# Weighted one-hots of a graph layer: from VectorE's comparison to ScalarE's exponential of a distance

## The edit

Before, VectorE makes the plain one-hots of a chunk in one comparison, and ScalarE scales them with the weight, the exponential of the shifted score. After, ScalarE makes the distance |row - source| of each edge and row, and then the weighted one-hot as exp(shifted score - 200 x distance): the weight where the distance is 0, and zero elsewhere. The score is shifted by an Identity in place of the Exp. The source numbers of the edges are kept as f32 instead of bf16, and GpSimd's iota for the comparison is gone. The transposed one-hots stay with VectorE.

```
+APART = 200.0
...
-        lo = sb(lists, "src_in_block", [PARTS, NTS], bf16)
+        lo = sb(lists, "src_in_block", [PARTS, NTS], f32)
...
-        oh = sb(lists, "src_onehots", [PARTS, 2, QUADS_PER_CHUNK, PARTS, QUAD], bf16)
+        off = sb(lists, "src_distances", [PARTS, 2, QUAD, PARTS], bf16)
...
         def gpsimd_lists(e):
-            e.iota(row1c[:, :, :], [[1, PARTS], [0, QUAD]], base=1, channel_multiplier=0, allow_small_or_imprecise_dtypes=True)
...
                 q = step - 2
                 if 0 <= q < limit:
-                    c = q // QUADS_PER_CHUNK
                     e.wait_ge(scored, q + 1)
-                    e.activation(wexp[:, q % 3, :], score[:, q * QUAD:(q + 1) * QUAD], ACT.Exp, bias=NSHIFT).then_inc(weights_made, 1)
-                    e.wait_ge(weights_made, q + 1)
-                    e.wait_ge(onehots_made, c + 1)
+                    e.activation(shifted[:, q % 3, :], score[:, q * QUAD:(q + 1) * QUAD], ACT.Identity, bias=NSHIFT).then_inc(scores_shifted, 1)
+                    e.wait_ge(scores_shifted, q + 1)
+                    e.wait_ge(distances_made, q + 1)
                     if q >= 3:
                         e.wait_ge(totalled, q - 2)
                     for j in range(QUAD):
-                        made = e.activation(ohw[:, q % 3, j, :], oh[:, c % 2, q % QUADS_PER_CHUNK, :, j], ACT.Copy, scale=wexp[:, q % 3, j:j + 1])
+                        made = e.activation(ohw[:, q % 3, j, :], off[:, q % 2, j, :], ACT.Exp, bias=shifted[:, q % 3, j:j + 1], scale=-APART)
                     made.then_inc(weighted, 1)
+                q = step - 1
+                if 0 <= q < limit:
+                    if q >= 2:
+                        e.wait_ge(weighted, q - 1)
+                    for j in range(QUAD):
+                        t = q * QUAD + j
+                        made = e.activation(off[:, q % 2, j, :], row1[:, :], ACT.Abs, bias=lo[:, t:t + 1], scale=-1.0)
+                    made.then_inc(distances_made, 1)
...
-        def onehots(e, c):
-            if c >= 2:
-                e.wait_ge(weighted, (c - 1) * QUADS_PER_CHUNK)
-            e.tensor_tensor(oh[:, c % 2, :, :, :], lo[:, c * CHUNK:(c + 1) * CHUNK].rearrange("p (q a j) -> p q a j", a=1, j=QUAD)
-                            .to_broadcast([PARTS, QUADS_PER_CHUNK, PARTS, QUAD]),
-                            row1c[:, :, :].rearrange("p (a n) j -> p a n j", a=1).to_broadcast([PARTS, QUADS_PER_CHUNK, PARTS, QUAD]),
-                            ALU.is_equal).then_inc(onehots_made, 1)
...
                     if q % QUADS_PER_CHUNK == 1:
                         turned_onehots(e, c)
-                    elif q % QUADS_PER_CHUNK == 3:
-                        onehots(e, c)
```

More of the change, by code:

```diff
@@ L882, in gnn_program @@
         ephi = sb(lists, "e_times_phi", [PARTS, 2, QUAD, A], f32)
-        wexp = sb(lists, "edge_weight", [PARTS, 3, QUAD], f32)
-        row1c = sb(lists, "row_1_to_128_quad", [PARTS, PARTS, QUAD], bf16)
+        shifted = sb(lists, "score_less_shift", [PARTS, 3, QUAD], f32)
         part0 = sb(lists, "partition_number_from_0", [PARTS, 1], f32)
@@ L985, in gnn_program @@
         sums_cleared_vector = sem("sums_cleared_vector")
-        onehots_made, onehots_T_made = sem("src_onehots_made"), sem("src_onehots_T_made")
+        distances_made, onehots_T_made = sem("src_distances_made"), sem("src_onehots_T_made")
         query_summed = sem("query_summed")
         queried, added_qk, tanh_made = sem("queried"), sem("added_qk"), sem("tanh_made")
-        times_phi, scored, weights_made, weighted = sem("times_phi"), sem("scored"), sem("weights_made"), sem("weighted")
+        times_phi, scored, scores_shifted, weighted = sem("times_phi"), sem("scored"), sem("scores_shifted"), sem("weighted")
         totalled, accumulated = sem("totalled"), sem("accumulated")
@@ L994, in gnn_program @@
         leave = {k: sem(f"pass_next_{k}") for k in ENGINES if k != "sync"}
-        pass_sems = [*gathered, *rows_by_sync, *lows_loaded, sums_cleared_vector, onehots_made, onehots_T_made, query_summed, queried, added_qk, tanh_made,
-                     times_phi, scored, weights_made, weighted, totalled, accumulated, row_max, core_max, shift_made, eps_made, *steps_over.values()]
+        pass_sems = [*gathered, *rows_by_sync, *lows_loaded, sums_cleared_vector, distances_made, onehots_T_made, query_summed, queried, added_qk, tanh_made,
+                     times_phi, scored, scores_shifted, weighted, totalled, accumulated, row_max, core_max, shift_made, eps_made, *steps_over.values()]
         QK, SM = [[bank[0], bank[1]], [bank[2], bank[3]]], [bank[4], bank[5], bank[6], bank[7]]
@@ L1163, in vector_steps @@
                     turned_onehots(e, step // QUADS_PER_CHUNK)
-                    onehots(e, step // QUADS_PER_CHUNK)
                 if step < 3:
```

## The program it belongs to

```
# X: 12500 x 128; src, dst: 412500 edges (Wq, Wk: 128 x 64; Wphi: 64)
q = (X @ Wq)[src]
k = (X @ Wk)[dst]
e = tanh(q + k)
scores = e @ Wphi
scores = scores - max(scores)
exp_scores = exp(scores)
denom = segment_sum(exp_scores, src)
alpha = exp_scores / (denom[src] + 1e-09)
msg = alpha[:, None] * ((X @ Wy_w + Wy_b)[dst] + e @ We)
out = layernorm(X + segment_sum(msg, src))
```

## Baseline

| | us |
|---|---|
| Median of 3 runs | 5711.25 |
| The profiled execution's own time | 5706.26 |
| Its span | 5704.5 |
| PE busy | 3760.1 (66%) |
| DVE (VectorE) busy | 4435.4 (78%) |
| ACT (ScalarE) busy | 2749.4 (48%) |
| POOL (GpSimd) busy | 3596.8 (63%) |

### One profiled run, no edit

How to read it: one execution, slowest core, us unless ns; L and a number is a source line. 1 busy time by engine, 2 the same in 40 slices (tenths; PEclk the granted TensorE clock), 3 DMA queues, 4 the chain that set the end, 5 groups by cost and what they waited for, 6 DMA issues and landing times. The chain is left out here.

```text
span 5704.5 us, 88097 instructions
## 1 busy us (share of the span) xinstructions
PE 3760.1 (66%) x19333; PEld 2769.8 (49%) x19333; DVE 4435.4 (78%) x9850; ACT 2749.4 (48%) x10900; POOL 3596.8 (63%) x3540
## 2 busy tenths in 40 slices
PE   7799999993555555555555555555555566565556
PEld 6555555553444444444444444444444444444446
DVE  7688888886777777777777777777777777777777
ACT  3688888882333343333333333333333333343346
POOL 1033323335777777777777777777777777777771
PEclk9866666666676677767776767676777766766778
DMA  2200000003333333333333333333333333333334
GB/s 84 69 5 4 4 4 4 4 4 94 103 103 104 103 102 104 103 103 100 101 102 102 105 102 104 103 103 102 103 100 105 99 105 102 103 102 102 102 96 106
DMA packets 283763, 477.87 MB, mean 84 GB/s; under 512 B 94209, under 2 KB 203363, under 8 KB 282984
## 3 DMA queue, kind: packets, MB, share of 16 engines
q0 software_dynamic: 165184, 324.30, 22.3%
q1 hardware_dynamic: 100262, 142.95, 7.4%
q10 hardware_dynamic: 17794, 4.91, 0.4%
HBM read 456.43 MB, written 20.60 MB: 84 GB/s over the span
## 5 line engine op out<-in xcount | busy, mean ns | idle before, releaser
L1086 POOL DMA_INDIRECT gathered<-table,dst_rows x3276 | 3258.3, 995 | 1032.3 <-issue 973.0
L1120 PE MATMUL bank<-gathered,weighted_onehots 128*128 128x193 f32 x6592 | 1952.2, 462 | 1554.8 <-DVE block_sums L1207 1548.3
L1120 PEld LDWEIGHTS bank<-gathered,weighted_onehots 128*128 128x128 f32 x6592 | 1609.6, 271 | 1765.0 <-issue 1045.0
L1207 DVE TENSOR_TENSOR block_sums<-block_sums,bank 128x193 f32 x3296 | 1168.1, 354 | 523.0 <-issue 112.3
L1129 ACT ACTIVATE gathered<-gathered 128x256 f32<-128x256 f32 x824 | 346.3, 420 | 2289.5 <-DVE gathered L1177 2289.5
L1173 DVE TENSOR_REDUCE gathered<-bank 128x128 f32<-128x384 f32 x1648 | 839.6, 552 | 406.5 <-DMA gathered<-table,dst_rows 395.5
L1140 ACT ACTIVATE weighted_onehots<-src_onehots,edge_weight 128x128 f32<-128x128 bf16 x3296 | 1072.8, 396 | 26.9
L817 ACT ACTIVATE places_past_far<-bank,stat 128x98 bf16<-128x98 f32 x2727 | 884.7, 400 | 128.3 <-DVE place_col L800 85.8
L859 POOL DMA_INDIRECT sorted_list<-sorted_groups,unit_destinations x248 | 317.5, 1280 | 812.9 <-DVE sorted_groups L787 749.0
L1109 PE MATMUL bank<-q_parts,src_onehots_T 128*128 x3296 | 623.2, 323 | 265.5 <-DVE gathered L1177 231.8
L817 ACT ACTIVATION_READ_ACCUMULATOR places_past_far<-bank,stat 128x1 f32 x2727 | 704.8, 265 | 0.0
(11 more groups left out here) (183 smaller groups left out, 2179.2 us busy)
## 6 DMA issues: line engine op xcount, KB each, us to landing
src_in_block_rows<-src_in_block_list SPq DMA_DIRECT2D x206, 512.0 KB
gathered<-table,dst_rows POOLq DMA_INDIRECT x3276
gathered<-table SPq DMA_DIRECT2D x2560, 0.8 KB
table<-in_x SPq DMA_DIRECT2D x4, 1562.5 KB
x_in<-in_x SPq DMA_DIRECT2D x24, 256.0 KB, 2.8
x_again<-in_x SPq DMA_DIRECT2D x48, 128.0 KB, 2.3
out<-out_rows SPq DMA_DIRECT2D x48, 128.0 KB, 1.9
sorted_list<-sorted_groups,unit_destinations POOLq DMA_INDIRECT x248, 2.5
```

The costliest lines, as they stand in the source:

```text
L1086: e.indirect_dma_start(slot[:, r, j, 0:ROW], None, table, bass.IndirectOffsetOnAxis(ap=gidx[:, t:t + 1].bitcast(u32), axis=0)).then_inc(ga ...
L1120: made = e.matmul(SM[q % 2 * 2 + j // 2][:, o:o + SUMS], ohw[:, q % 3, j, :], slot[:, r, j, A:SLOT], start=True, stop=True)
L1207: e.tensor_tensor(sums[:, bass.ds(b, SUMS)], sums[:, bass.ds(b, SUMS)], SM[q % 2 * 2 + j // 2][:, o:o + SUMS], ALU.add).then_inc(accumulat ...
```

## On the chip

The kernel now needs 1.7% less time.

The kernel after the change takes 5616.41 us (median of 8 runs, 5606.87 to 5632.99), beside 5713.11 us of the kernel before in the same runs: ratio 0.9833, 95% interval 0.9815 to 0.985. It is 96.7 us faster; forecast were 112 us.

A forecast was written before the change was run, and what follows sets the result against it. GpSimd's gathers and their issue were taken to bound the kernel. Removing the plain comparison's slowing saves about 125 us, less 10 to 15 for the transposed comparison: 5711 - 112 = 5599 us, 8 in 10 between 5565 and 5655.

The forecast's parts named there:

- What bounds the kernel: Main part: GpSimd's 3276 gathers take 3258.3 us, plus 1032.3 us idle, 973.0 of it issue; together 4290.6 of 5704.5 us.
- ScalarE's new work is free: ScalarE before its tanh: 3296 added distances, 1.3 us for a quad, fit into 2.8 us of idle time.
- The size: Whole kernel: 112 us off, from 5711 to 5599 us, by gathers no longer slowed beside the plain comparison.
- 0.6 us for each of 206 comparisons: Gathers starting beside VectorE's plain comparison: average cost from ten read in the timeline, about 125 us in all.
- the shorter transposed comparison at new phases: VectorE's comparison for the transposed one-hots, about 0.75 us, stays; with phases moved it may take 10 to 15 us more.
- the long gather as ending just past the comparison: GpSimd gather starting 0.09 us after VectorE's plain comparison: takes 1.94 us and ends just past it.
- My first theory after the result: VectorE's plain comparison: only its bf16 form holds up gathers; from f32, the kernel before would take 5600 to 5650 us.

## Review

### Why the prediction was right, and its reason only half

**The main cause.** VectorE's plain comparison held up GpSimd's gathers, and the gathers set the time. Without it the gathers take 95.7 us less (3258.3 to 3162.6 us) and the kernel 96.7 us less (5713.11 to 5616.41 us). With the comparison put back on the changed kernel (and the scores kept in a smaller ring, to make room), the gathers took 3264.9 us again and the kernel 5718.16 us. No run shows another source of the gain.

**What bounds the kernel: right.** The prediction read the gaps ahead of GpSimd's gathers as issue, not as waits, and so took 3276 gathers of 946 ns and the gap of about 0.3 us as the pace. In every run the gap's sum is 1031.5 to 1040.2 us, and the kernel's time follows what the gathers take above 946 ns (the times come from three groups of runs, in which the kernel before took 5713, 5724 and 5709 us):

| Kernel | above 946 ns, us | time, us | VectorE busy, us |
|---|---|---|---|
| after the change | 63.5 | 5616.41 | 4216.6 |
| with a one-input sum of 2.28 us added | 83.7 | 5633.68 | 4637.3 |
| before the change | 159.2 | 5713.11 | 4435.4 |
| after, bf16 comparison back (1.22 us) | 165.8 | 5718.16 | 4438.5 |
| before, comparison from f32 (2.28 us) | 384.0 | 5936.94 | 4657.1 |
| after, f32 comparison back (2.28 us) | 389.7 | 5941.01 | 4659.2 |

From the first row to the last the second column grows by 326.2 us and the third by 324.6 us. VectorE's load does not order the times.

**ScalarE's new work is free: right.** The prediction fitted 1.3 us per quad of distances into ScalarE's idle 2.8 us. Its idle time ahead of the tanh fell from 2289.5 to 1252.4 us, and with the comparison back the changed kernel is as fast as the kernel before (0.9989, 0.997 to 1.0008), although ScalarE does the additional 1039.5 us in it.

**The size: 15 us too much.** The terms were 0.6 us for each of 206 comparisons, from ten of them, less about 13 us for the shorter transposed comparison at new phases. Measured over all, the plain comparison's share was 114.9 us, or 0.56 us each, not 125; the transposed comparison's grew by 16.8 us (32.2 to 49.0), nearly all of it on gathers that started during it (19.1 to 34.6), and the rest by 2.4. So 114.9 - 16.8 - 2.4 = 95.7 us against 112. A sample of ten from a spread of 0 to 1.0 us was the weaker part; that the phases would move and give something back was in the sum, a few us too small.

**What was still unexplained.** The prediction did not say why the comparison holds a gather. It also read the long gather as ending just past the comparison; by its own two rows that gather ends 0.81 us past it (4016.96 + 1.94 = 4018.90 beside 4016.87 + 1.22 = 4018.09), almost as long as a whole gather. The terms of the sum are durations of gathers, and do not depend on this reading. My first theory after the result, that the bf16 form does it and an f32 form would not, was wrong by some 300 us: the f32 comparison, 2.28 us instead of 1.22, took the kernel before to 5937 us where 5600 to 5650 were expected. It is not VectorE's load either: a sum of one input, as long, left the kernel at 5634 us, and of 357 gathers that started during it, with over 0.2 us of it left, none took over 1.0 us. What is left for the plain comparison is that it reads both operands from SBUF. The sum also differs in writing only 16 elements per partition, so the output could be the cause by that run alone; but VectorE's short operations in the trace of the kernel after the change speak against it. Of the 66 products of two SBUF inputs (e_times_phi, 0.42 us) that started before a gather and lasted over 0.2 us into it, 48 came with a gather over 1.0 us, and the other 18 had started less than 0.03 us before it; of 448 additions to block_sums at that place, which write SBUF but read one operand from PSUM, none did. The timeline of the kernel after the change shows one of each:

```profile
1674.99 0.42 DVE L1181 TENSOR_TENSOR e_times_phi<-gathered,phi 128x256 f32<-128x256 f32 x1
1675.06 1.17 POOL L1085 DMA_INDIRECT gathered<-table,dst_rows  x1 [0.30 <-issue]
```
```profile
1390.76 1.81 DVE L1202 TENSOR_TENSOR block_sums<-block_sums,bank 128x193 f32 x4
1390.85 0.95 POOL L1085 DMA_INDIRECT gathered<-table,dst_rows  x1 [0.30 <-issue]
```

The Trainium skill (SBUF — State Buffer, Who interferes with whom) says that a VectorE instruction with two SBUF inputs contends with a GpSimd instruction that reads SBUF, since its second input comes through a read port that both share. The runs agree: 389.7 us above 946 ns with the f32 comparison of two inputs, 83.7 us with the sum of one. That the port is the shared thing no run here shows directly.

Two operands from SBUF are not the only thing that holds a gather. The comparison for the transposed one-hots reads one tensor from SBUF, in bf16, and of 130 gathers that started during it, with over 0.2 us of it left, 88 took over 1.0 us in the kernel after the change. No run separates why this form holds gathers and the f32 sum does not.

### What to carry to other kernels

Where GpSimd's DMA issue sets the pace, look at the spread of one issue's duration, not only at its mean: median 946 and mean 995 ns named 159 us to be had at most, and the timeline beside the long ones named the operation. A VectorE operation that reads two tensors from SBUF is then worth shortening, or moving to an engine that stands idle, by what it adds to GpSimd's issues and not by its own duration; going to f32 makes it worse, and an f32 sum of one such input left the gathers that started during it alone. One input is no guarantee: the transposed comparison in bf16 holds gathers too. Changing one such operation moves the phases of the others, so some of the gain comes back as loss elsewhere (16.8 us here).

### What the runs showed of the hardware that was not expected

- A held gather ends a fixed time after the operation that holds it: 0.82 us after the comparison's end in the median, with the bf16 and with the f32 form alike. As an undisturbed gather takes 0.946 us, it seems to be stopped about 0.13 us after its start (an estimate, 0.946 - 0.82) and to run on from there. A comparison that begins 0.2 to 0.4 us after a gather's start leaves that gather at its median of 946 ns and holds the next one if it lasts until then.
- The f32 comparison therefore holds some gather nearly every time (its shortest span, 2.27 us, is longer than the distance of 1.25 us from gather to gather), 1.63 us on average (336.0 us / 206), while the bf16 one of 1.22 us, a little shorter than that distance, holds none about one time in five (163 gathers held by 206 comparisons) and costs 0.56 us on average.
- The comparison for the transposed one-hots, bf16 with one SBUF tensor, is most of the 63.5 us that are left (49.0), and holds gathers at two points. A gather that starts during it is held as by the plain comparison and ends 0.82 us after it in the median; this is 34.6 of the 49.0 us. In this timeline of the kernel after the change it is 0.81 us (4106.73 + 0.74 = 4107.47, 4106.81 + 1.47 = 4108.28):

```profile
4106.73 0.74 DVE L1153 TENSOR_SCALAR src_onehots_T<-src_in_block_rows,partition_number_from 128x2048 bf16<-128x2048 bf16 x1
4106.81 1.47 POOL L1085 DMA_INDIRECT gathered<-table,dst_rows  x1 [0.30 <-issue]
```

The other point comes later: where the comparison starts 0.1 to 0.5 us into a gather, that gather mostly takes 1.0 to 1.3 us, 11.6 of the 49.0 us. Here it starts 0.21 us into the gather, which then ends 0.12 us after it (4006.51 + 0.74 = 4007.25, 4006.30 + 1.07 = 4007.37):

```profile
4006.30 1.07 POOL L1085 DMA_INDIRECT gathered<-table,dst_rows  x1 [0.30 <-issue]
4006.51 0.74 DVE L1153 TENSOR_SCALAR src_onehots_T<-src_in_block_rows,partition_number_from 128x2048 bf16<-128x2048 bf16 x1
```

The Trainium skill (SBUF — State Buffer, A bandwidth-pool intuition that's wrong) has a GpSimd DMA beside a VectorE tensor_copy wait for VectorE's end and some 115 ns more, since its descriptors cannot be written before; at the later point this trace agrees with its 0.12 us, and at the earlier one it shows 0.82 us. That the later stop is the descriptors' writing was not tried.
